# Router logits and coefficients: from TensorE matmuls to VectorE transpositions of 32x32 squares

## Chip, cores and metric

One Trainium2 chip, one of its cores. The metric is the device time of one execution in microseconds; the figure quoted is the median of the runs. One further execution is profiled, and the rows below come from that one.

## What is computed

A sequence of 1024 tokens with 256 features, for a batch of 2, goes through two layers. The first is a mixture of experts beside a shared expert; the second multiplies the result, seen as a 256x1024 matrix, by a modulated and normalised 256x256 weight. The part that matters here is the router of the first layer:

```python
gate_in = concat([full_agg, hp_agg, wp_agg], -1)       # means over token segments
gate_logits = gate_in @ gate_w + gate_b                # [2, 4]
mod = silu(time_cond) @ time_w + time_b                # [2, 8]
scale, shift = split(mod, 2, -1)
gate_scores = softmax(gate_logits * (1 + scale) + shift)
topk_w, topk_i = top_k(gate_scores, 2)
w_be = ...                                             # the two weights, normalised, by expert
for e in range(4):
    y = gelu(x @ ew1[e] + eb1[e]) @ ew2[e] + eb2[e]
    out = out + w_be[:, e] * mask[e] * y               # masks drop a token segment
out = out + gelu(x @ sw1 + sb1) @ sw2 + sb2            # shared expert
```

So the router needs two contractions over the features, which lie on the 128 partitions (12 numbers for each batch), then some arithmetic on two partitions, and then its coefficients on all 128 partitions again (18 numbers for each batch), because they scale rows of the feature-major accumulators.

## The kernel before, in words

**Steps and chunks.** The work of the first layer is a list of 12 steps `t` (the shared expert for four half-batches, then two experts for each of two batches, each in two halves). A step has 8 chunks `j` of 128 hidden units, and n = 8t + j counts them. Each matrix product is three matmuls on operands split in a high and a low part (`product`, L788 to L791): two such products make the hidden chunk (`first(n)`, into `hid`), two its share of the output (`second(n-3, c)`, into `mlp`; the lag of 3 chunks is `LAG`). ScalarE takes GELU of a hidden chunk (L532), VectorE splits the result in `h_hi` (L749) and `h_lo` (L751), and TensorE uses them three chunks later. Rings of four `hid` banks, three `gelu` and four `h` buffers tie the engines together.

**Order written by hand.** Each engine runs one instruction stream in program order. What isn't the chunk's own work is hung on a chunk by a table named `after`: on TensorE at L857, on ScalarE at L515, on VectorE at L728. An entry (t, j) is issued behind the chunk's own instructions on VectorE and ScalarE, and ahead of them on TensorE. Weight splitting (`low_weights`) comes last in a chunk.

**The router.** VectorE sums tokens by segment (`sum_tokens`, L564; groups 0 to 3 at chunks (1,0), (1,1), (1,5), (1,7)) into `seg_sum`, and finishes `silu` at (1,4). GpSimd has combined the gate weights in `seg_w` long before. TensorE's `logits` (L793), ahead of chunk (2,2), makes 6 small matmuls of `seg_sum` with `seg_w` and 2 of `silu` with `time_w`, in full fp32, so that each shows twice in the trace. VectorE copies the 12 numbers of each batch from PSUM at (2,1) (`copy_logits`, L585). GpSimd computes the probabilities (L395 to L407), VectorE picks the top two at (2,4) (`pick_top`, L589), which sets `top_ready`. From that SyncE reads the expert numbers and starts loading that expert's weights (L304 to L322), and GpSimd makes the coefficients (L410 to L428) and puts them on a diagonal (`coef_diag`, L430, with the identity `ident2`). TensorE's `spread_coef` (L809), ahead of (3,1), multiplies a block of ones by that diagonal, so that every partition gets all 36 numbers; VectorE copies them and makes the expert biases at (3,0) (`copy_coef`, L594). ScalarE adds those biases from chunk (3,3) on (`add_biases`, L475), and splits the first expert's weights from chunk (2,6) on (`high_weights`, L486, which waits for the load).

**The queues.** GpSimd makes the identity and `ones` first of all (L362 to L376), then constants. ScalarE waits for the identity before a first small GELU that brings in its table (L449), and TensorE waits for it behind its 8 warm-up matmuls (L863). TensorE's `bank_read` (L855) makes the second layer of steps 2 and 3 wait until VectorE has copied logits and coefficients out of the bank that it is about to overwrite.

Of the kernel before, what the change touches and what calls it, by code (L numbers as in the profile page):

```python
# [8 lines left out]
ALU = mybir.AluOpType  # L9
ACT = mybir.ActivationFunctionType  # L10
AX_X = mybir.AxisListType.X
AX_XY = mybir.AxisListType.XY

P = 128
# [6 lines left out]
B, L, D, E, H = 2, 1024, 256, 4, 1024  # L21
R = L // D
RH = R // 2
DC = D // P
# [3 lines left out]
SLOTS = 2  # L28
SEG = 3
# [3 lines left out]
GROUPS = 2 * B  # L33
COEF = SLOTS * SEG + SEG * E
LOADS = 1 + B * SLOTS

# [23 lines left out]

SQ = 32
QUARTERS = P // SQ
# [34 lines left out]
def build(nc, xt, w1s, w1e, w2s, w2e, b1e, small, mod_it, mod_oi, cond_rep, squares, out):  # L97
    with ExitStack() as ctx:
        def sb(name, shape, dt=F32):
            return ctx.enter_context(nc.sbuf_tensor(name, shape, dt))  # L100

        def sem(name):
            return ctx.enter_context(nc.semaphore(name))
# [18 lines left out]
        seg_sum = sb("seg_sum", [P, SEG, DC, B])  # L122
        avg_w = sb("avg_w", [P, AGG, DC, E])
        seg_w = sb("seg_w", [P, SEG, DC, E])
        silu_t = sb("silu_t", [P, DC, B])
        silu_e = sb("silu_e", [P, DC, B])
        silu = sb("silu", [P, DC, B])
        base_e = sb("base_e", [P, E])
        lg = sb("lg", [B, 3 * E])
        lt = sb("lt", [B, 8, E])  # L130
# [3 lines left out]
        rt = sb("rt", [B, 8, SLOTS])  # L134
        ident2 = sb("ident2", [B, B])
        iota_e = sb("iota_e", [B, E])
        seg_mask = sb("seg_mask", [B, 2, E])
        coef_row = sb("coef_row", [B, COEF])
        coef_diag = sb("coef_diag", [B, B, COEF])
        coef = sb("coef", [P, B, COEF])  # L140
        bias_t = sb("bias_t", [P, B, SEG, E])
# [19 lines left out]
        rows_lo = sb("rows_lo", [P, IC, HALF], F32R)  # L161
        ident = sb("ident", [P, P])
        warm = sb("warm", [P, P])
        table_warm = sb("table_warm", [P, 1])
        ones = sb("ones", [B, P])

        hid = [ctx.enter_context(nc.psum_tensor(f"hid{n}", [P, HALF], F32)) for n in range(HID_RING)]
        mlp = [[ctx.enter_context(nc.psum_tensor(f"mlp{q}{c}", [P, HALF], F32)) for c in range(DC)] for q in range(2)]
# [12 lines left out]
        dve_step = sem("dve_step")  # L181
        ident_ready = sem("ident_ready")
        warm_ready = sem("warm_ready")
        consts_ready = sem("consts_ready")
# [10 lines left out]
        silu_ready = sem("silu_ready")  # L195
        seg_w_ready = sem("seg_w_ready")
        seg_sum_ready = sem("seg_sum_ready")
        router_in_psum = sem("router_in_psum")
        logits_ready = sem("logits_ready")
        prob_ready = sem("prob_ready")  # L200
        top_ready = sem("top_ready")
        diag_ready = sem("diag_ready")
        coef_in_psum = sem("coef_in_psum")
        coef_ready = sem("coef_ready")
# [12 lines left out]
        acc_ready = sem("acc_ready")  # L217
# [6 lines left out]
        y_ready = sem("y_ready")  # L224
# [52 lines left out]
        def of_small(name, pattern=None, parts=P, **sizes):  # L277
            at = sm[0:parts, SMALL_AT[name]]
            return at if pattern is None else at.rearrange(pattern, **sizes)
# [73 lines left out]
        def _(pool):  # L353
            chain = [0]

            def link(ins):
                chain[0] += 1
                ins.then_inc(pool_step, 1)
                pool.wait_ge(pool_step, chain[0])

            g = nc.gpsimd
            link(g.memset(ident[:], 0.0))  # L362
            g.affine_select(out=ident[:], in_=ident[:], compare_op=ALU.not_equal, fill=1.0, base=0,
                            pattern=[[-1, P]], channel_multiplier=1).then_inc(ident_ready, 1)
            g.memset(ones[:], 1.0)
            g.memset(base_e[:], EULER)
# [7 lines left out]
            g.memset(prob[:], -1.0).then_inc(consts_ready, 1)  # L374
            pool.wait_ge(ident_ready, 1)
            g.tensor_copy(ident2[:], ident[0:B, 0:B])  # L376

# [7 lines left out]
            for a, tokens in enumerate((L, L - (WRIST - HEAD), L - HEAD)):  # L385
                last = g.tensor_scalar(avg_w[:, a], gate_w[:, a], 1.0 / tokens, None, ALU.mult)
# [30 lines left out]
            link(g.tensor_scalar(rt[:, 4:6], rt[:, 4:6], 1.0, None, ALU.add))  # L417
            by_slot = coef_row[:, 0:SLOTS * SEG].rearrange("b (s g) -> b s g", g=SEG)
            by_expert = coef_row[:, SLOTS * SEG:].rearrange("b (g e) -> b g e", e=E)
            g.tensor_tensor(by_slot[:, :, 0], rt[:, 2], rt[:, 4], ALU.mult)  # L420
# [5 lines left out]
            link(g.tensor_tensor(by_expert[:, 2], lt[:, 0], lt[:, 1], ALU.add))  # L426
            link(g.tensor_tensor(by_expert[:, 0], by_expert[:, 2], seg_mask[:, 0], ALU.mult))
            link(g.tensor_tensor(by_expert[:, 1], by_expert[:, 2], seg_mask[:, 1], ALU.mult))  # L428
            for b in range(B):
                last = g.tensor_scalar(coef_diag[:, b], coef_row[:], ident2[:, b:b + 1], None, ALU.mult)  # L430
            last.then_inc(diag_ready, 1)

# [5 lines left out]
            for b in range(B):  # L438
                last = g.tensor_tensor(mod_p[:, b], mod_p[:, b], mod_p[:, b], ALU.mult)
# [6 lines left out]
        def _(act):  # L446
            act.dma_start(w1_raw[:, 0:1], w1s[:, 0:1]).then_inc(sw1_landed[0], 16)
            act.dma_start(sm[:], small).then_inc(small_landed, 16)
            act.wait_ge(ident_ready, 1)  # L449
            nc.scalar.activation(table_warm[:], ident[:, 0:1], ACT.Gelu_apprx_tanh)  # L450

# [102 lines left out]
        def _(dve):  # L554
            chain = [0]

            def link(ins):
                chain[0] += 1
                ins.then_inc(dve_step, 1)
                dve.wait_ge(dve_step, chain[0])  # L560
# [23 lines left out]

            def copy_logits(_):  # L585
                dve.wait_ge(router_in_psum, 1)
                v.tensor_copy(lg[:], mlp[0][0][0:B, 0:3 * E]).then_inc(logits_ready, 1)

# [4 lines left out]

            def copy_coef(_):  # L594
                dve.wait_ge(coef_in_psum, 1)
                v.tensor_copy(coef[:].rearrange("p b k -> p (b k)"), mlp[1][0][:, 0:B * COEF]).then_inc(coef_ready, 1)
                dve.wait_ge(coef_ready, 1)
                eb2 = of_small("eb2", "p (c e) -> p c e", c=DC)
                for c in range(DC):
                    link(v.tensor_tensor(bias_t[:], coef[:, :, SLOTS * SEG:].rearrange("p b (g e) -> p b g e", e=E),  # L600
                                         eb2[:, c, :].unsqueeze(1).unsqueeze(1).to_broadcast([P, B, SEG, E]), ALU.mult))
                    v.tensor_reduce(bias[:, c], bias_t[:], AX_X, ALU.add).then_inc(bias_ready, 1)
                    dve.wait_ge(bias_ready, c + 1)
# [103 lines left out]
            def scale_low(n):  # L707
                dve.wait_ge(h_scaled, n - HC * T_LAST + 1)
                for s, _, _, i0, i1 in pieces(1):
# [19 lines left out]
                     (0, 4): [(low_w2, 2)], (0, 5): [(low_x, 1)], (0, 7): [(low_w2, 3)],  # L729
                     (1, 0): [(sum_tokens, 0)], (1, 1): [(sum_tokens, 1)], (1, 4): [(silu_of_cond, 0), (low_x, 2)],  # L730
                     (1, 5): [(sum_tokens, 2)], (1, 6): [(low_x, 3)], (1, 7): [(sum_tokens, 3)],
                     (2, 1): [(copy_logits, 0)], (2, 4): [(pick_top, 0)], (3, 0): [(copy_coef, 0)],
                     (4, 4): [(scale_mod, 0)], (4, 5): [(high_mod, 0)], (4, 6): [(low_mod, 0)],
# [49 lines left out]
        def _(pe):  # L783
# [8 lines left out]

            def logits(_):  # L793
                pe.wait_ge(seg_sum_ready, 1)
                pe.wait_ge(seg_w_ready, 1)
                pe.wait_ge(silu_ready, 1)
                pe.wait_ge(acc_ready, DC)
                time_w = of_small("time_w", "p (c e) -> p c e", c=DC)
                to = mlp[0][0]
                for a in range(SEG):  # L800
                    for c in range(DC):
                        nc.tensor.matmul(to[0:B, 0:E], seg_sum[:, a, c], seg_w[:, a, c],  # L802
                                         start=(a + c == 0), stop=(a == SEG - 1 and c == DC - 1))
                for c in range(DC):
                    last = nc.tensor.matmul(to[0:B, E:3 * E], silu[:, c], time_w[:, c],  # L805
                                            start=(c == 0), stop=(c == DC - 1))
                last.then_inc(router_in_psum, 1)

            def spread_coef(_):  # L809
                pe.wait_ge(diag_ready, 1)  # L810
                pe.wait_ge(acc_ready, DC * 2)
                nc.tensor.matmul(mlp[1][0][:, 0:B * COEF], ones[:], coef_diag[:].rearrange("b c k -> b (c k)"),  # L812
                                 start=True, stop=True).then_inc(coef_in_psum, 1)

            def second_last(n, r):
# [26 lines left out]
            def conv(k):  # L842
# [3 lines left out]
                for o in range(DC):  # L846
                    os = slice(o * P, (o + 1) * P)
                    for i in range(IC):
# [5 lines left out]

            bank_read = {2: (logits_ready, 1), 3: (coef_ready, 1), 9: (y_ready, DC)}  # L855

            after = {(2, 2): [(logits, 0)], (3, 1): [(spread_coef, 0)],  # L857
                     (9, 1): [(conv, 0)], (10, 6): [(conv, 1)]}
            EXPERT_LOADS = [(3, j) for j in (2, 3, 4, 5)]

            pe.wait_ge(warm_ready, 1)
            warm_up(WARM_UPS)
            pe.wait_ge(ident_ready, 1)  # L863

# [177 lines left out]
```

## Time and profile before

| | us |
|---|---|
| median of 3 runs (272.09, 272.42, 272.09) | 272.09 |
| the profiled execution | 272.13 |
| its span in the profile | 270.3 |
| outside the span | 1.83 |

| engine | busy us | share of the span |
|---|---|---|
| TensorE matmuls (PE) | 266.4 | 99% |
| TensorE weight loads (PEld) | 226.9 | 84% |
| VectorE (DVE) | 185.1 | 68% |
| ScalarE (ACT) | 114.8 | 42% |
| GpSimd (POOL) | 23.1 | 9% |

A share of busy time is a mean over the whole span; an engine is shown busy from the start of an instruction to its modelled end, so that overlapping matmuls count once. What is decisive at a place is which wait ends last there.

### The profile page before, as it was taken

How to read it: one execution, taken by the hardware profiler on the slowest of the kernel's cores; microseconds unless marked ns; L12 is line 12 of the kernel's file. 1: busy time of each engine (PE TensorE's matmuls, PEld its weight loads, DVE VectorE, ACT ScalarE, POOL GpSimd, SP SyncE). 2: the span in 40 equal slices, each digit the busy share in tenths (PEclk: the TensorE clock that was granted, in tenths of full speed). 3: DMA queues.
4: the chain of work that ended last, by engine and by line, in shares of the span. 5: the costliest groups of instructions: out<-in, count | busy, mean ns of one | idle time of the engine just before them, and what ended most of it. 6: DMA issues, size and time to landing. Idle time of an engine off the chain costs nothing.

```text
span 270.3 us, 3829 instructions
## 1 busy us (share of the span) xinstructions
PE 266.4 (99%) x1294; PEld 226.9 (84%) x1294; DVE 185.1 (68%) x390; ACT 114.8 (42%) x211; POOL 23.1 (9%) x63
## 2 busy tenths in 40 slices
PE   8999999999999999999999999999999999999995
PEld 7788888788788888888888888889999988888995
DVE  3796789463698479866559557558989476538365
ACT  4673332222556564445453523247623331276650
POOL 4400000248700000000100000000000000000000
PEclk9999999999999999999999999999999999999999
DMA  6860000004404401340000421310020300140404
GB/s 213 254 276 2 0 1 0 2 1 140 173 2 155 158 0 22 139 156 2 2 2 2 156 85 75 116 45 2 2 80 19 139 2 2 80 158 2 155 4 155
DMA packets 8384, 20.17 MB, mean 75 GB/s; under 512 B 1568, under 2 KB 4384, under 8 KB 7328
## 3 DMA queue, kind: packets, MB, share of 16 engines
q1 hardware_dynamic: 7920, 19.42, 20.5%
q8 instruction: 23, 0.38, 0.5%
q10 hardware_dynamic: 432, 0.30, 0.3%
q14 instruction: 9, 0.07, 0.1%
HBM read 15.52 MB, written 4.19 MB: 73 GB/s over the span
## 4 chain that ended last, share of the span: by engine, by line
PE 99%; DVE 0%; issue 0%
PE hid L789 16%; PE hid L790 16%; PE hid L791 16%; PE mlp L791 16%; PE mlp L790 16%; PE mlp L789 16%; PE hid L786 1%; PE hid L903 0%; PE hid L908 0%; DVE acc L778 0%; PE hid L905 0%; PE mlp L802 0%; PE mlp L812 0%; DVE warm L716 0%; PE mlp L805 0%
## 5 line engine op out<-in xcount | busy, mean ns | idle before, releaser
L532 ACT ACTIVATE gelu<-hid,b 128x512 f32<-128x512 f32 x64 | 44.2, 690 | 93.6 <-PE hid L791 93.5
L749 DVE CAST h_hi<-gelu 128x512 fp32r<-128x512 f32 x88 | 37.5, 426 | 61.3 <-ACT gelu L532 60.9
L789 PE MATMUL hid<-x_hi,w_hi 128*128 128x512 f32 (+1 forms) x190 | 72.3, 381 | 0.0
L790 PE MATMUL hid<-x_lo,w_hi 128*128 128x512 f32 (+1 forms) x190 | 71.9, 378 | 0.0
L791 PE MATMUL hid<-x_hi,w_lo 128*128 128x512 f32 (+1 forms) x190 | 71.8, 378 | 0.0
L789 PE MATMUL mlp<-h_hi,w_hi 128*128 128x512 f32 (+1 forms) x176 | 66.4, 377 | 0.0
L791 PE MATMUL mlp<-h_hi,w_lo 128*128 128x512 f32 (+1 forms) x176 | 66.4, 377 | 0.0
L790 PE MATMUL mlp<-h_lo,w_hi 128*128 128x512 f32 (+1 forms) x176 | 66.3, 377 | 0.0
L751 DVE TENSOR_TENSOR h_lo<-gelu,h_hi 128x512 fp32r<-128x512 f32 x88 | 61.6, 700 | 3.0
L789 PEld LDWEIGHTS hid<-x_hi,w_hi 128*128 128x128 f32 x190 | 35.7, 188 | 6.7 <-DVE w_lo L677 0.5
L791 PEld LDWEIGHTS hid<-x_hi,w_lo 128*128 128x128 f32 x190 | 35.7, 188 | 6.2
L790 PEld LDWEIGHTS hid<-x_lo,w_hi 128*128 128x128 f32 x190 | 35.7, 188 | 6.0
L532 ACT ACTIVATE gelu<-hid,sm 128x512 f32<-128x512 f32 x32 | 22.0, 688 | 41.3 <-PE hid L791 41.2
L790 PEld LDWEIGHTS mlp<-h_lo,w_hi 128*128 128x128 f32 x176 | 33.0, 188 | 5.7
L789 PEld LDWEIGHTS mlp<-h_hi,w_hi 128*128 128x128 f32 x176 | 33.0, 188 | 5.7
L791 PEld LDWEIGHTS mlp<-h_hi,w_lo 128*128 128x128 f32 x176 | 33.0, 188 | 5.6
L670 DVE SCALAR_TENSOR_TENSOR acc<-mlp,coef,acc 128x170 f32<-128x170 f32 (+2 forms) x58 | 15.9, 339 | 0.0
L711 DVE SCALAR_TENSOR_TENSOR h_lo<-gelu,coef,h_hi 128x170 fp32r<-128x170 f32 (+1 forms) x24 | 8.0, 390 | 10.1 <-ACT h_hi L508 10.1
L702 DVE TENSOR_TENSOR w_lo<-w_raw,w_hi 128x512 fp32r<-128x512 f32 x16 | 11.8, 737 | 0.1
L494 ACT ACTIVATE w_hi<-w_raw 128x512 fp32r<-128x512 f32 x16 | 10.0, 623 | 4.3 <-DMA w_raw<-in_w1e_dram 4.3
L482 ACT ACTIVATE acc<-acc,bias 128x170 f32<-128x170 f32 (+2 forms) x32 | 11.0, 393 | 0.0
L704 DVE TENSOR_TENSOR w_lo<-w_raw,w_hi 128x512 fp32r<-128x512 f32 x16 | 10.9, 684 | 0.0
(140 smaller groups left out, 197.7 us busy)
## 6 DMA issues: line engine op xcount, KB each, us to landing
w_raw<-in_w1e_dram SPq DMA_DIRECT2D x4, 1024.0 KB, 4.8
w_raw<-in_w2e_dram SPq DMA_DIRECT2D x4, 1024.0 KB, 4.9
squares_dram<-turned SPq DMA_DIRECT2D x4, 512.0 KB, 2.6
acc<-in_xt_dram SPq DMA_DIRECT2D x3, 512.0 KB, 7.5
rows<-squares_dram SPq DMA_DIRECT2D x12, 128.0 KB, 2.9
out_dram<-acc SPq DMA_DIRECT2D x6, 256.0 KB, 2.1
w_raw<-in_w1s_dram SPq DMA_DIRECT2D x3, 256.0 KB, 4.4
w_raw<-in_w2s_dram SPq DMA_DIRECT2D x1, 768.0 KB, 5.8
```

What stands on the lines that cost most here:

```text
L482: last = nc.scalar.activation(to, to, ACT.Identity, bias=bias[:, c, b, s:s + 1])
L494: last = nc.scalar.activation(w1_hi[:, u, q], w1_raw[:, q], ACT.Copy)
L532: nc.scalar.activation(gelu[:, n % G_RING], hid_bank(n)[:], ACT.Gelu_apprx_tanh, bias=by).then_inc(gelu_ready, 1)
L670: last = v.scalar_tensor_tensor(out=to, in0=of, scalar=coef[:, b, k:k + 1], in1=to, op0=ALU.mult, op1=ALU.add)
L702: v.tensor_tensor(w1_lo[:, u, q], w1_raw[:, q], w1_hi[:, u, q], ALU.subtract).then_inc(w1_ready, 1)
L704: v.tensor_tensor(w2_lo[:, u, q], w2_raw[:, q], w2_hi[:, u, q], ALU.subtract).then_inc(w2_ready, 1)
L711: last = v.scalar_tensor_tensor(out=of_block(h_lo[:, n % H_RING], i0, i1), in0=of_block(gelu[:, n % G_RING], i0, i1), scalar=coef[:, B - 1 ...
L749: v.tensor_copy(h_hi[:, n % H_RING], gelu[:, n % G_RING]).then_inc(h_hi_ready, 1)
L751: v.tensor_tensor(h_lo[:, n % H_RING], gelu[:, n % G_RING], h_hi[:, n % H_RING], ALU.subtract).then_inc(h_ready, 1)
L789: nc.tensor.matmul(to, s_hi, m_hi, start=first, stop=False)
L790: nc.tensor.matmul(to, s_hi, m_lo, start=False, stop=False)
L791: return nc.tensor.matmul(to, s_lo, m_hi, start=False, stop=final)
```

## The change

The logits' contraction over partitions is done on VectorE. `share_logits` at (1,7) multiplies on every partition (4 products) and sums what lies on the same partition (2 reductions). `sum_logits` at (2,0) transposes 32x32 squares, reduces along the row, transposes the four quarters of 32 partitions into one, and reduces again: 7 instructions, of which 5 are transpositions. The coefficients are spread in `spread_coef` at (3,0): one transposition, one copy that repeats each number 32 times, and 4 transpositions that write the four quarters. TensorE's `logits` and `spread_coef`, their two waits of `bank_read` and the identity are gone; GpSimd zeroes three padded tiles instead of making the identity, and no longer makes the diagonal. Some entries move: `sum_tokens` 0, 1, 2, 3 from (1,0), (1,1), (1,5), (1,7) to (0,6), (1,0), (1,1), (1,5); `pick_top` from (2,4) to (2,3); the biases (`make_bias`) from (3,0) to (3,1). The first GELU waits for `warm` and not for the identity.

```diff
+            g.memset(logit_p[:], 0.0)
+            g.memset(logit_q[:], 0.0)
+            g.memset(coef_row[:], 0.0)
-            link(g.memset(ident[:], 0.0))
-            g.affine_select(out=ident[:], ...).then_inc(ident_ready, 1)
-            g.memset(ones[:], 1.0)
...
-            pool.wait_ge(ident_ready, 1)
-            g.tensor_copy(ident2[:], ident[0:B, 0:B])
...
-            for b in range(B):
-                last = g.tensor_scalar(coef_diag[:, b], coef_row[:], ident2[:, b:b + 1], None, ALU.mult)
-            last.then_inc(diag_ready, 1)
+            g.tensor_tensor(by_expert[:, 1], ...).then_inc(coef_row_ready, 1)
...
-            act.wait_ge(ident_ready, 1)
-            nc.scalar.activation(table_warm[:], ident[:, 0:1], ACT.Gelu_apprx_tanh)
+            act.wait_ge(warm_ready, 1)
+            nc.scalar.activation(table_warm[:], warm[:, 0:1], ACT.Gelu_apprx_tanh)
...
+            def share_logits(_):
+                dve.wait_ge(consts_ready, 1)
+                dve.wait_ge(seg_sum_ready, 1)
+                dve.wait_ge(seg_w_ready, 1)
+                dve.wait_ge(silu_ready, 1)
+                time_w = of_small("time_w", "p (c e) -> p c e", c=DC)
+                for b in range(B):
+                    v.tensor_tensor(gate_p[:, b], seg_w[:].rearrange("p a c e -> p (a c) e"),
+                                    seg_sum[:, :, :, b].rearrange("p a c -> p (a c)").unsqueeze(2).to_broadcast([P, SEG * DC, E]),
+                                    ALU.mult)
+                    last = v.tensor_tensor(time_p[:, b], time_w, silu[:, :, b].unsqueeze(2).to_broadcast([P, DC, 2 * E]), ALU.mult)
+                link(last)
+                v.tensor_reduce(logit_p[:, :, 0:E], gate_p[:].rearrange("p b k e -> p b e k"), AX_X, ALU.add)
+                link(v.tensor_reduce(logit_p[:, :, E:NUM_LOGIT], time_p[:].rearrange("p b k e -> p b e k"), AX_X, ALU.add))
+
+            def sum_logits(_):
+                link(v.transpose(logit_t[:].rearrange("p b s -> p (b s)"), logit_p[:].rearrange("p b s -> p (b s)")))
+                link(v.tensor_reduce(logit_q[:, 0:B], logit_t[:], AX_X, ALU.add))
+                for q in range(QUARTERS):
+                    last = v.transpose(logit_row[:, q], logit_q[SQ * q:SQ * (q + 1)])
+                link(last)
+                v.tensor_reduce(lg[:], logit_row[0:B].rearrange("b q k -> b k q")[:, 0:NUM_LOGIT], AX_X, ALU.add).then_inc(logits_ready, 1)
...
+            def spread_coef(_):
+                dve.wait_ge(coef_row_ready, 1)
+                link(v.transpose(coef_col[:], coef_row[:]))
+                link(v.tensor_copy(coef_wide[:], coef_col[:, 0:B].unsqueeze(2).to_broadcast([SQ, B, SQ])))
+                for q in range(QUARTERS):
+                    last = v.transpose(coef[SQ * q:SQ * (q + 1)].rearrange("p b s -> p (b s)"), coef_wide[:].rearrange("p b s -> p (b s)"))
+                last.then_inc(coef_ready, 1)
...
-                     (1, 0): [(sum_tokens, 0)], (1, 1): [(sum_tokens, 1)], (1, 4): [(silu_of_cond, 0), (low_x, 2)],
-                     (1, 5): [(sum_tokens, 2)], (1, 6): [(low_x, 3)], (1, 7): [(sum_tokens, 3)],
-                     (2, 1): [(copy_logits, 0)], (2, 4): [(pick_top, 0)], (3, 0): [(copy_coef, 0)],
+                     (0, 6): [(sum_tokens, 0)], (1, 0): [(sum_tokens, 1)], (1, 1): [(sum_tokens, 2)],
+                     (1, 4): [(silu_of_cond, 0), (low_x, 2)], (1, 5): [(sum_tokens, 3)], (1, 6): [(low_x, 3)],
+                     (1, 7): [(share_logits, 0)], (2, 0): [(sum_logits, 0)],
+                     (2, 3): [(pick_top, 0)], (3, 0): [(spread_coef, 0)], (3, 1): [(make_bias, 0)],
...
-            bank_read = {2: (logits_ready, 1), 3: (coef_ready, 1), 9: (y_ready, DC)}
+            bank_read = {9: (y_ready, DC)}
-            after = {(2, 2): [(logits, 0)], (3, 1): [(spread_coef, 0)],
-                     (9, 1): [(conv, 0)], (10, 6): [(conv, 1)]}
+            after = {(9, 1): [(conv, 0)], (10, 6): [(conv, 1)]}
...
             warm_up(WARM_UPS)
-            pe.wait_ge(ident_ready, 1)
```

## Rows read from the trace of the kernel before

**Rows 1.** The page's span and its first part: busy us (share of the span) xinstructions.

```profile
span 270.3 us, 3829 instructions
PE 266.4 (99%) x1294; PEld 226.9 (84%) x1294; DVE 185.1 (68%) x390; ACT 114.8 (42%) x211; POOL 23.1 (9%) x63
```

**Rows 2.** The page's chain that ended last, shares of the span by engine.

```profile
PE 99%; DVE 0%; issue 0%
```

**Rows 3.** The waits: who waited for whom, us in total, times, longest us.

```profile
PE hid L786 <- DVE warm L716: 1.0, 1, 1.0
...
ACT gelu L532 <- PE hid L791: 134.8, 88, 4.9
```

**Rows 4.** Windows, PE alone: stretch, its length, busy us (xinstructions), granted clock, DMA.

```profile
46.48:49.20 2.72, 2.72 (x14) 1.00 0.02 6
49.20:52.62 3.42, 3.42 (x30) 1.00 0.00 0
52.62:68.94 16.32, 16.32 (x74) 1.00 0.26 91
68.94:72.22 3.28, 3.28 (x16) 1.00 0.48 194
```

**Rows 5.** Timeline of PE around the logits: start us, us, instruction.

```profile
50.33 0.39 PE L791 MATMUL mlp<-h_hi,w_lo 128*128 128x512 f32 x1
50.65 0.44 PE L802 MATMUL mlp<-seg_w,seg_sum 128*2 128x4 f32 x12
...
51.13 0.50 PE L789 MATMUL hid<-x_hi,w_hi 128*128 128x512 f32 x1
```

**Rows 6.** Timeline of PE around the spreading of the coefficients.

```profile
70.39 0.41 PE L812 MATMUL mlp<-coef_diag,ones 2*128 2x36 f32 x2
70.73 0.50 PE L789 MATMUL hid<-x_hi,w_hi 128*128 128x512 f32 x1
```

**Rows 7.** Timeline of DVE: chunks (0,7), (1,7), (2,0), (2,1); idle before in brackets.

```profile
22.99 0.43 DVE L749 CAST h_hi<-gelu 128x512 fp32r<-128x512 f32 x1 [1.56 <-ACT gelu L532]
...
45.82 1.33 DVE L573 TENSOR_REDUCE run_sum<-acc 128x2 f32<-128x340 f32 x3
...
47.93 0.69 DVE L751 TENSOR_TENSOR h_lo<-gelu,h_hi 128x512 fp32r<-128x512 f32 x1
50.19 0.43 DVE L749 CAST h_hi<-gelu 128x512 fp32r<-128x512 f32 x1 [1.56 <-ACT gelu L532]
...
51.26 0.15 DVE L587 COPY lg<-mlp 2x12 f32<-2x12 f32 x1
```

**Rows 8.** DVE by line and shape: xcount, busy us, mean ns, idle before.

```profile
L630 DVE STREAM_TRANSPOSE turned<-acc 128x512 f32<-128x512 f32 x8 | 5.5, 702 | 0.1
...
L573 DVE TENSOR_REDUCE run_sum<-acc 128x2 f32<-128x340 f32 x10 | 4.7, 500 | 0.0
...
L600 DVE TENSOR_TENSOR bias_t<-coef,sm 128x24 f32<-128x24 f32 x2 | 0.4, 183 | 0.1
L602 DVE TENSOR_REDUCE bias<-bias_t 128x6 f32<-128x24 f32 x2 | 0.4, 179 | 0.1
```

**Rows 9.** Timelines of POOL and DVE: from the logits to the top two.

```profile
56.90 0.76 POOL L407 TENSOR_SCALAR prob<-lt,rt 2x4 f32<-2x4 f32 x1
...
57.40 0.74 DVE L663 SCALAR_TENSOR_TENSOR acc<-mlp,sm,acc 128x512 f32<-128x512 f32 x1
...
60.12 0.15 DVE L591 MAX8 top<-prob 2x8 f32<-2x8 f32 x1
...
66.54 0.19 POOL L428 TENSOR_TENSOR coef_row<-coef_row,seg_mask 2x4 f32<-2x4 f32 x1
```

**Rows 10.** Timelines of ACT, DVE and PE: the first expert's weights and what follows them.

```profile
68.64 0.63 ACT L494 ACTIVATE w_hi<-w_raw 128x512 fp32r<-128x512 f32 x1 [4.26 <-DMA w_raw<-in_w1e_dram]
...
70.42 1.41 DVE L751 TENSOR_TENSOR h_lo<-gelu,h_hi 128x512 fp32r<-128x512 f32 x1
...
74.94 0.39 PE L789 MATMUL mlp<-h_hi,w_hi 128*128 128x512 f32 x1
...
78.96 0.61 ACT L482 ACTIVATE acc<-acc,bias 128x170 f32<-128x170 f32 x2
```

More of the change, by code:

```diff
@@ L34 @@
 COEF = SLOTS * SEG + SEG * E
+SQ = 32
+NUM_LOGIT = 3 * E
 LOADS = 1 + B * SLOTS
@@ L55 @@
 PARTS = [(0, 0, RH, 6), (0, RH, RH, 7), (1, 0, RH, 10)]
-SQ = 32
 QUARTERS = P // SQ
@@ L128, in build @@
         base_e = sb("base_e", [P, E])
-        lg = sb("lg", [B, 3 * E])
+        lg = sb("lg", [B, NUM_LOGIT])
+        gate_p = sb("gate_p", [P, B, SEG * DC, E])
+        time_p = sb("time_p", [P, B, DC, 2 * E])
+        logit_p = sb("logit_p", [P, B, SQ])
+        logit_t = sb("logit_t", [P, B, SQ])
+        logit_q = sb("logit_q", [P, SQ])
+        logit_row = sb("logit_row", [SQ, QUARTERS, SQ])
         lt = sb("lt", [B, 8, E])
@@ L134, in build @@
         rt = sb("rt", [B, 8, SLOTS])
-        ident2 = sb("ident2", [B, B])
         iota_e = sb("iota_e", [B, E])
         seg_mask = sb("seg_mask", [B, 2, E])
-        coef_row = sb("coef_row", [B, COEF])
-        coef_diag = sb("coef_diag", [B, B, COEF])
-        coef = sb("coef", [P, B, COEF])
+        coef_row = sb("coef_row", [SQ, SQ])
+        coef_col = sb("coef_col", [SQ, SQ])
+        coef_wide = sb("coef_wide", [SQ, B, SQ])
+        coef = sb("coef", [P, B, SQ])
         bias_t = sb("bias_t", [P, B, SEG, E])
@@ L161, in build @@
         rows_lo = sb("rows_lo", [P, IC, HALF], F32R)
-        ident = sb("ident", [P, P])
         warm = sb("warm", [P, P])
         table_warm = sb("table_warm", [P, 1])
-        ones = sb("ones", [B, P])
         hid = [ctx.enter_context(nc.psum_tensor(f"hid{n}", [P, HALF], F32)) for n in range(HID_RING)]
@@ L181, in build @@
         dve_step = sem("dve_step")
-        ident_ready = sem("ident_ready")
         warm_ready = sem("warm_ready")
@@ L197, in build @@
         seg_sum_ready = sem("seg_sum_ready")
-        router_in_psum = sem("router_in_psum")
         logits_ready = sem("logits_ready")
@@ L201, in build @@
         top_ready = sem("top_ready")
-        diag_ready = sem("diag_ready")
-        coef_in_psum = sem("coef_in_psum")
+        coef_row_ready = sem("coef_row_ready")
         coef_ready = sem("coef_ready")
@@ L361, in _ @@
             g = nc.gpsimd
-            link(g.memset(ident[:], 0.0))
-            g.affine_select(out=ident[:], in_=ident[:], compare_op=ALU.not_equal, fill=1.0, base=0,
-                            pattern=[[-1, P]], channel_multiplier=1).then_inc(ident_ready, 1)
-            g.memset(ones[:], 1.0)
+            g.memset(logit_p[:], 0.0)
+            g.memset(logit_q[:], 0.0)
+            g.memset(coef_row[:], 0.0)
             g.memset(base_e[:], EULER)
@@ L417, in _ @@
             link(g.tensor_scalar(rt[:, 4:6], rt[:, 4:6], 1.0, None, ALU.add))
-            by_slot = coef_row[:, 0:SLOTS * SEG].rearrange("b (s g) -> b s g", g=SEG)
-            by_expert = coef_row[:, SLOTS * SEG:].rearrange("b (g e) -> b g e", e=E)
+            by_slot = coef_row[0:B, 0:SLOTS * SEG].rearrange("b (s g) -> b s g", g=SEG)
+            by_expert = coef_row[0:B, SLOTS * SEG:COEF].rearrange("b (g e) -> b g e", e=E)
             g.tensor_tensor(by_slot[:, :, 0], rt[:, 2], rt[:, 4], ALU.mult)
@@ L426, in _ @@
             link(g.tensor_tensor(by_expert[:, 2], lt[:, 0], lt[:, 1], ALU.add))
-            link(g.tensor_tensor(by_expert[:, 0], by_expert[:, 2], seg_mask[:, 0], ALU.mult))
-            link(g.tensor_tensor(by_expert[:, 1], by_expert[:, 2], seg_mask[:, 1], ALU.mult))
-            for b in range(B):
-                last = g.tensor_scalar(coef_diag[:, b], coef_row[:], ident2[:, b:b + 1], None, ALU.mult)
-            last.then_inc(diag_ready, 1)
+            g.tensor_tensor(by_expert[:, 0], by_expert[:, 2], seg_mask[:, 0], ALU.mult)
+            g.tensor_tensor(by_expert[:, 1], by_expert[:, 2], seg_mask[:, 1], ALU.mult).then_inc(coef_row_ready, 1)
             pool.wait_ge(mod_landed, 48)
@@ L583, in silu_of_cond @@
                 v.tensor_tensor(silu[:], silu_e[:], cond_col, ALU.mult).then_inc(silu_ready, 1)
-            def copy_logits(_):
-                dve.wait_ge(router_in_psum, 1)
-                v.tensor_copy(lg[:], mlp[0][0][0:B, 0:3 * E]).then_inc(logits_ready, 1)
+            def share_logits(_):
[19 more added lines that the diff above has]
+                v.tensor_reduce(lg[:], logit_row[0:B].rearrange("b q k -> b k q")[:, 0:NUM_LOGIT], AX_X, ALU.add).then_inc(logits_ready, 1)
             def pick_top(_):
@@ L592, in pick_top, with make_bias @@
                 v.max_index(top_i[:], top[:], prob[:]).then_inc(top_ready, 1)
-            def copy_coef(_):
-                dve.wait_ge(coef_in_psum, 1)
-                v.tensor_copy(coef[:].rearrange("p b k -> p (b k)"), mlp[1][0][:, 0:B * COEF]).then_inc(coef_ready, 1)
+            def spread_coef(_):
[5 more added lines that the diff above has]
+                last.then_inc(coef_ready, 1)
+            def make_bias(_):
                 dve.wait_ge(coef_ready, 1)
@@ L599, in copy_coef @@
                 for c in range(DC):
-                    link(v.tensor_tensor(bias_t[:], coef[:, :, SLOTS * SEG:].rearrange("p b (g e) -> p b g e", e=E),
+                    link(v.tensor_tensor(bias_t[:], coef[:, :, SLOTS * SEG:COEF].rearrange("p b (g e) -> p b g e", e=E),
                                          eb2[:, c, :].unsqueeze(1).unsqueeze(1).to_broadcast([P, B, SEG, E]), ALU.mult))
@@ L791, in product @@
                 return nc.tensor.matmul(to, s_lo, m_hi, start=False, stop=final)
[L793 to L813, printed above, removed]
             def second_last(n, r):
```

## The prediction

> **What bounds the kernel now.** I read the page first: PE is busy for 266.4 of 270.3 us, with four other engines far below [rows 1], and the chain that ended last runs over PE for 99% [rows 2]. A busy PE could still be one that crawls, so I turn to the waits. PE has a single recorded wait, 1.0 us for the tile that its warm-up reads, while ScalarE waits 134.8 us in total for PE's hidden chunks [rows 3]. The windows settle it: with nothing in its way a chunk (12 matmuls of 512 columns) takes PE 2.72 us, and the six chunks from 52.62 to 68.94 take 16.32 us, which is 6 x 2.72 to the hundredth, at a granted clock of 1.00 [rows 4]. So in these steps PE issues at a fixed pace, and its pace sets the end. Only work that PE itself does, or a wait that reaches PE, can move the time.
>
> **What leaves PE.** The chunk into which the logits are put takes 3.42 us, the one with the coefficients 3.28 us [rows 4]. Against 2.72 that is 0.70 + 0.56 = 1.26 us. The timeline shows what this consists of. After the matmul at 50.33, the next start would be due 2.72/12 = 0.227 us later, at 50.56; the small ones start at 50.65, the next large one at 51.13, and it takes 0.50 us where others take 0.39 [rows 5]. So 0.48 us is the small matmuls' own slot, and 0.22 us is the gap ahead of them and the refilling behind. For the coefficients the slot is 70.73 - 70.39 = 0.34 us [rows 6]. If gap and refilling belonged to something that stays, the gain would be 0.48 + 0.34 = 0.82 us: that is its lower end. I take 1.26 us, since none of the neighbouring chunks shows such a gap. An upper end above 1.26 needs another PE wait that goes: the wait for the identity behind the warm-up is taken out, but the only PE wait listed is another one [rows 3], so I cost that at nothing; the two waits of bank_read never appear there either.
>
> **What VectorE takes on.** Prices for small instructions: a reduction of 24 elements takes 0.179 us, one of 340 takes 0.500 us, thus about 0.155 us plus 1.02 ns an element; a product of 24 takes 0.183 us; a linked step has some 0.05 us ahead of it (0.1 us for two) [rows 8]. Transpositions are known at 512 columns alone, 0.702 us [rows 8]. Their lower end is a small reduction's 0.18 us, their upper end the full 0.702 us whatever the size. I take the same slope and what it leaves as fixed part: 0.18 us plus 1.02 ns a column, which is 0.215 us for 32 and 0.247 us for 64, nearer the lower end because those tiles are 8 to 16 times smaller. Instructions that aren't linked overlap: three reductions of 0.500 us stand in 1.33 us [rows 7, 8], so each start comes 0.085 us before the end of the one ahead.
> - share_logits: four products 0.48, two reductions 0.31, two links 0.10: 0.9 us.
> - sum_logits: 0.247 + a reduction of 64, 0.22 + four transpositions of 32, 0.605 + a reduction of 48, 0.204 + three links 0.15: 1.43 us.
> - spread_coef: 0.215 + a copy of 64, 0.22 + four transpositions of 64, 0.73 + two links 0.10: 1.27 us.
>
> Together 3.6 us, against two copies that go. With the upper end for every transposition and no overlap, sum_logits is 5 x 0.702 + 0.42 + 0.15 = 4.1 us.
>
> The four quarter transpositions write, or read, another block of 32 partitions each time. The Trainium skill (VectorE: DVE Perf Modes, section on two Vector instructions with no wait between them) says that an instruction whose operand starts in another quarter of the partitions than the last one's is held until all earlier ones have finished. No row of before shows such a change of quarter. By that rule the two groups of four take 3 x 0.085 = 0.26 us more each, sum_logits 1.7 us and spread_coef 1.5 us, and the kernel's time stays what it is.
>
> **Why that costs nothing.** At (2,0) VectorE ends h_lo at 48.62 and has 1.56 us free until 50.19 [rows 7]; 1.43 us fits. Should it not fit, h_lo is late, and the next question is who waits for it: PE uses the h of chunk 15 at the end of the stretch with the logits, 52.62 [rows 4], and that of chunk 16 one chunk later, at 55.34, 6.7 us after it was done; with PE 0.70 us ahead 6.0 us are left. So 4.1 us fits as well. At (1,7) 0.9 us takes the place of sum_tokens, 1.33 us and more [rows 7]. (0,6) gets a sum_tokens of five reductions, about three of 0.500 and two small ones, some 1.5 us, into the 1.56 us that VectorE idles ahead of (0,7) [rows 7]. At (3,0) 1.27 us takes the place of a copy and four small instructions of 0.18 us [rows 8]; those four now cost their 0.9 us at (3,1).
>
> **Queues that it is moved past.** Logits would be ready at 48.6 + 1.43 = 50.0 instead of 51.41 (51.26 + 0.15 [rows 7]). GpSimd's chain from there to the end of the probabilities lasts 57.66 - 51.41 = 6.25 us [rows 9], so they are there at 56.3. pick_top at (2,3) comes behind the addition at 57.40, which with PE 0.70 us ahead starts at 56.7 and ends at 57.4 [rows 9]; so it waits for nothing. It sat at 60.12 before [rows 9]: top_ready comes 2.7 to 2.8 us earlier. SyncE's loads and GpSimd's coefficients hang on that alone and move with it. The first expert's weights, for which ScalarE idled 4.26 us until 68.64 [rows 10], land near 65.9, while ScalarE arrives 0.70 us earlier: its wait falls to about 2.2 us. That wait was hidden from PE: h_lo of chunk 23 was ready at 70.42 + 1.41 = 71.83 and used at 74.94 [rows 10], 3.1 us later. The cover becomes 3.1 + 2.75 - 1.26 = 4.6 us. The gain there buys nothing, but the change doesn't lean on it either. The biases at (3,1) are needed when ScalarE comes to them at 78.96, now 77.7 [rows 10]; Behind the h_lo that ended at 71.83 VectorE has two times a weight splitting, an h_hi and an h_lo (0.69 + 0.43 + 0.69, by the same shapes in rows 7), spread_coef and make_bias: 71.83 + 3.62 + 1.27 + 0.9 = 77.6 at worst, 74.9 if it moves with the weights. GpSimd's zeroed tiles and the missing identity lie in the first 2 us, ahead of anything that PE waits for.
>
> **Sum.** 272.13 (the profiled execution: span 270.3 plus 1.83 around it) - 0.70 - 0.56 + 0 = 270.87; the median of the runs is 0.04 lower. I say 270.85 us, 0.46% faster. A measurement of this kernel tells about 0.2%, 0.54 us, from no change.
>
> **Rivals.**
> 1. PE only looks like the bound, and something behind it sets the pace, so that 1.26 us is given back as a wait: 272.1 us. For it speaks that matmul busy time is a modelled one. The Trainium skill (Perfetto Trace Analysis, Identifying the Most-Contended Engine) says that TensorE is to be judged by its weight loads' share, not by matmul busy time; by that share, 84% [rows 1], PE would have room. Against it: ScalarE waits for PE in 88 of its chunks' starts [rows 3], and six chunks in a row keep 2.72 us exactly [rows 4]. Chance 0.04.
> 2. VectorE comes late at chunks 23 to 25. GpSimd's long products (they start after the coefficients, 66.73 [rows 9], now near 64.0) run beside VectorE, whose h_lo took 1.41 us there instead of 0.69 [rows 7, 10]; they now meet other chunks' work, with spread_coef and make_bias in line. For PE to wait, VectorE must lose more than the 4.6 us. If that happens, a small part of it reaches PE: 0.3 to 1.2 us, giving 271.2 to 272.1. Chance 0.06, two thirds of it still faster.
> 3. Slower: the logits come so late that the weights do. PE waits once chunk 23's h_lo is later than 73.68, that is once top_ready is later than 60.53 + 3.1 - 1.26 = 62.4, or the logits later than 62.4 - 0.4 - 6.25 = 55.7. sum_logits would need 7.1 us for that, and 8.4 us to make the kernel slower than before. If each of its seven instructions took the 1.41 us of the slowest VectorE row here [rows 10], the logits would come at 48.6 + 9.9 = 58.5, PE would stand 2.8 us, and the time be 272.13 - 1.26 + 2.8 = 273.7 us. Against it stands that even 0.702 us for each transposition gives 4.1 us. Chance 0.03.
>
> **Numbers.** The forecast has 0.87. Faster: 0.87 + 0.04 from rival 2 = 0.91. Same: rival 1's 0.04 and 0.02 from rival 2 = 0.06. Slower: 0.03. The range's upper end holds the smaller gain, 272.13 - 0.82 = 271.3, and the mild part of rival 2: 271.5. Its lower end is the forecast less 0.4, about the 0.33 us by which the runs of before differ: 270.4.
>
> **What the profile after would show.** Right: PE with 18 matmuls fewer, 1276; the two stretches of rows 4 that took 3.42 and 3.28 us at 2.72; still one PE wait; VectorE near 188.4 us busy; transpositions of 32 and 64 columns at 0.2 to 0.25 us; the top two near 57.4; ScalarE's wait for the first expert's weights near 2.2 us. Wrong: a PE wait for h_lo between 50 and 80 us (rivals 2 and 3), or a PE without the small matmuls whose chunks take longer than 2.72 us (rival 1). If the quarter transpositions follow each other without overlap, the rule on held instructions applies.

## The result, and the profile after

The changed kernel takes 270.91 us (median of 6 runs, 270.69 to 271.20) against 272.16 us before; the ratio is 0.9952, with a 95% interval of 0.9942 to 0.9962. That is 1.25 us faster; 1.26 were forecast. The page of the kernel after begins so:

```profile
span 269.0 us, 3805 instructions
PE 265.1 (99%) x1276; PEld 226.4 (84%) x1276; DVE 190.4 (71%) x407; ACT 114.8 (43%) x211; POOL 23.1 (9%) x60
```

PE has the 18 matmuls fewer and is still busy for 99% [rows 1]. Where the time came from is read in PE's timeline (start us, us, instruction), from one chunk's first product for mlp to the next, over the stretches of [rows 4]:

```profile
49.09 0.39 PE L815 MATMUL mlp<-h_hi,w_hi 128*128 128x512 f32 x1
...
50.22 0.39 PE L817 MATMUL mlp<-h_hi,w_lo 128*128 128x512 f32 x1
50.45 0.39 PE L815 MATMUL hid<-x_hi,w_hi 128*128 128x512 f32 x1
...
51.81 0.39 PE L815 MATMUL mlp<-h_hi,w_hi 128*128 128x512 f32 x1
...
68.13 0.39 PE L815 MATMUL mlp<-h_hi,w_hi 128*128 128x512 f32 x1
...
70.85 0.39 PE L815 MATMUL mlp<-h_hi,w_hi 128*128 128x512 f32 x1
...
73.57 0.39 PE L815 MATMUL mlp<-h_hi,w_hi 128*128 128x512 f32 x1
```

The chunk that held the logits takes 51.81 - 49.09 = 2.72 us where it took 3.42; the six behind it 16.32 us as before; the one that held the coefficients 70.85 - 68.13 = 2.72 us where it took 3.28. At 50.22 and 50.45, where the logits stood [rows 5], two large matmuls follow each other at the usual 0.23 us. Followed from chunk to chunk, the changed kernel is 0.11 us ahead up to the first of these stretches (49.09 against 49.20), 0.81 us behind it, and 1.37 us from the end of the second (70.85 against 72.22) to the last step (240.55 against 241.92). So the two stretches are the only places where PE's chunks gain. The 0.11 us was there at the first product for mlp (11.01 against 11.12); the profiled executions differ by more than that among themselves up to this point, as the last section shows.

The waits (us in total, times, longest) list no new one for PE; ScalarE's for the first expert's weights fell from 4.26 us [rows 10] to 2.7:

```profile
ACT w_hi L490 <- DMA w_raw<-in_w1e_dram: 2.7, 1, 2.7
...
PE hid L812 <- DVE warm L741: 1.0, 1, 1.0
...
DVE top L608 <- POOL prob L406: 0.2, 1, 0.2
```

What VectorE took on is in its timeline (start, us, instruction, idle before in brackets):

```profile
48.46 0.24 DVE L599 STREAM_TRANSPOSE logit_t<-logit_p 128x64 f32<-128x64 f32 x1
48.73 0.22 DVE L600 TENSOR_REDUCE logit_q<-logit_t 128x2 f32<-128x64 f32 x1
48.98 0.84 DVE L602 STREAM_TRANSPOSE logit_row<-logit_q 32x32 f32<-32x32 f32 x4
49.86 0.23 DVE L604 TENSOR_REDUCE lg<-logit_row 2x12 f32<-2x48 f32 x1
50.08 0.43 DVE L775 CAST h_hi<-gelu 128x512 fp32r<-128x512 f32 x1
...
57.52 0.16 DVE L608 MAX8 top<-prob 2x8 f32<-2x8 f32 x1 [0.18 <-POOL prob L406]
...
57.79 0.15 DVE L609 FIND_INDEX8 top_i<-top,prob 2x8 uint32<-2x8 f32 x1
...
64.14 3.21 DVE L777 TENSOR_TENSOR h_lo<-gelu,h_hi 128x512 fp32r<-128x512 f32 x1
...
68.57 1.41 DVE L777 TENSOR_TENSOR h_lo<-gelu,h_hi 128x512 fp32r<-128x512 f32 x1
...
71.56 0.19 DVE L615 STREAM_TRANSPOSE coef_col<-coef_row 32x32 f32<-32x32 f32 x1
71.78 0.18 DVE L616 COPY coef_wide<-coef_col 32x64 f32<-32x64 f32 x1
72.00 0.98 DVE L618 STREAM_TRANSPOSE coef<-coef_wide 32x64 f32<-32x64 f32 x4
```

sum_logits runs from 48.46 to 50.09 and fills the room of 1.56 us [rows 7] to the last: the next h_hi starts at 50.08, without idle time and, with the whole kernel 0.11 us earlier at that point, as it did before at 50.19. Two things stand there that before did not: h_lo of chunk 22 takes 3.21 us, and the top two wait 0.18 us for GpSimd. Neither shows in PE.

### The profile page after: what moved, and what is told of

It reads as the page before. It is cut to its first block, busy times and chain, and to the rows that moved or that the text cites. A ratio compares the mean times of both kernels' runs of the same rounds, so it can differ in the third digit from the quotient of the medians.

```text
span 269.0 us, 3805 instructions
## 1 busy us (share of the span) xinstructions
PE 265.1 (99%) x1276; PEld 226.4 (84%) x1276; DVE 190.4 (71%) x407; ACT 114.8 (43%) x211; POOL 23.1 (9%) x60
## 4 chain that ended last, share of the span: by engine, by line
PE 99%; DVE 0%; issue 0%
PE hid L815 16%; PE hid L816 16%; PE hid L817 16%; PE mlp L817 16%; PE mlp L816 16%; PE mlp L815 16%; PE hid L812 1%; PE hid L905 0%; PE hid L910 0%; DVE acc L804 0%; PE hid L907 0%; DVE warm L741 0%
## 5 line engine op out<-in xcount | busy, mean ns | idle before, releaser
L777 DVE TENSOR_TENSOR h_lo<-gelu,h_hi 128x512 fp32r<-128x512 f32 x88 | 64.1, 729 | 3.0
L727 DVE TENSOR_TENSOR w_lo<-w_raw,w_hi 128x512 fp32r<-128x512 f32 x16 | 10.9, 684 | 0.1
L729 DVE TENSOR_TENSOR w_lo<-w_raw,w_hi 128x512 fp32r<-128x512 f32 x16 | 10.9, 684 | 0.0
```

Source lines behind the costliest of these rows:

```text
L727: v.tensor_tensor(w1_lo[:, u, q], w1_raw[:, q], w1_hi[:, u, q], ALU.subtract).then_inc(w1_ready, 1)
L729: v.tensor_tensor(w2_lo[:, u, q], w2_raw[:, q], w2_hi[:, u, q], ALU.subtract).then_inc(w2_ready, 1)
L777: v.tensor_tensor(h_lo[:, n % H_RING], gelu[:, n % G_RING], h_hi[:, n % H_RING], ALU.subtract).then_inc(h_ready, 1)
```

## The experiments

All times below are medians; the kernel before ran beside each, at 272.12 to 272.21 us.

**One block back at a time.** The logits back on TensorE, with the copy out of PSUM at (2,1) and the top two at (2,4):

```diff
-                     (1, 7): [(share_logits, 0)], (2, 0): [(sum_logits, 0)],
-                     (2, 3): [(pick_top, 0)], ...
+                     (2, 1): [(copy_logits, 0)],
+                     (2, 4): [(pick_top, 0)], ...
...
-            bank_read = {9: (y_ready, DC)}
-            after = {(9, 1): [(conv, 0)], ...
+            bank_read = {2: (logits_ready, 1), 9: (y_ready, DC)}
+            after = {(2, 2): [(logits, 0)], (9, 1): [(conv, 0)], ...
```

> The changed kernel with the logits back on TensorE (its 8 small matmuls ahead of chunk (2,2), the copy out of PSUM at (2,1), the top two at (2,4)); the coefficients stay on VectorE. My theory (each block costs PE what its chunk is longer): the chunk with the logits takes 3.42 us again, the one at (3,1) stays at 2.72, the time is 270.91 + 0.70 = 271.6 us. Rival (the gain came from the router's result being earlier): the whole gain goes, 272.1 us, although only one block is back.

Measured: 271.64 us (ratio to before 0.9982, 0.9973 to 0.9991). PE's timeline:

```profile
49.23 0.39 PE L820 MATMUL mlp<-h_hi,w_hi 128*128 128x512 f32 x1
...
50.68 0.45 PE L833 MATMUL mlp<-seg_w,seg_sum 128*2 128x4 f32 x12
...
51.16 0.50 PE L820 MATMUL hid<-x_hi,w_hi 128*128 128x512 f32 x1
...
52.65 0.39 PE L820 MATMUL mlp<-h_hi,w_hi 128*128 128x512 f32 x1
```

From product to product the chunk takes 52.65 - 49.23 = 3.42 us, as before; the coefficients alone bring 272.18 - 271.64 = 0.54 us, 0.56 expected.

The coefficients back on TensorE, the logits on VectorE:

```diff
-            g.tensor_tensor(by_expert[:, 1], ...).then_inc(coef_row_ready, 1)
+            for b in range(B):
+                last = g.tensor_scalar(coef_diag[:, b], coef_row[0:B, 0:COEF], ident2[:, b:b + 1], None, ALU.mult)
+            last.then_inc(diag_ready, 1)
...
-                dve.wait_ge(coef_row_ready, 1)
-                link(v.transpose(coef_col[:], coef_row[:]))
...
+                dve.wait_ge(coef_in_psum, 1)
+                v.tensor_copy(coef[:, :, 0:COEF], mlp[1][0][:, 0:B * COEF].rearrange("p (b k) -> p b k", b=B)).then_inc(coef_ready, 1)
...
-            bank_read = {9: (y_ready, DC)}
-            after = {(9, 1): [(conv, 0)], ...
+            bank_read = {3: (coef_ready, 1), 9: (y_ready, DC)}
+            after = {(3, 1): [(spread_coef, 0)], (9, 1): [(conv, 0)], ...
```

> The changed kernel with the coefficients spread by TensorE again (diagonal on GpSimd, one small matmul ahead of chunk (3,1), copy out of PSUM at (3,0)); the logits stay on VectorE. My theory: the chunk with it takes 3.28 us again, the one at (2,2) 2.72, the time is 270.91 + 0.56 = 271.5 us. Rival (earlier router result is the gain): nothing lost, 270.9 us, because the top two are as early as in the changed kernel.

Measured: 271.42 us (0.9971, 0.9961 to 0.9982).

```profile
67.98 0.39 PE L822 MATMUL mlp<-h_hi,w_hi 128*128 128x512 f32 x1
...
69.43 0.41 PE L829 MATMUL mlp<-coef_diag,ones 2*128 2x36 f32 x2
69.76 0.50 PE L822 MATMUL hid<-x_hi,w_hi 128*128 128x512 f32 x1
...
71.26 0.39 PE L822 MATMUL mlp<-h_hi,w_hi 128*128 128x512 f32 x1
```

That chunk takes 71.26 - 67.98 = 3.28 us again. The logits alone bring 272.18 - 271.42 = 0.76 us, 0.70 expected. The two parts together make 1.30 us, against 1.25 us for both at once: within the scatter they add up. The rival, that the router's earlier result is the gain, has the wrong order: this kernel has the early top two and still lost 0.5 us.

**What in a block costs.** Only the waits:

```diff
+            def wait_logits(_):
+                pe.wait_ge(seg_sum_ready, 1)
+                pe.wait_ge(seg_w_ready, 1)
+                pe.wait_ge(silu_ready, 1)
+                pe.wait_ge(acc_ready, DC)
+            def wait_coef(_):
+                pe.wait_ge(coef_row_ready, 1)
+                pe.wait_ge(acc_ready, DC * 2)
...
-            bank_read = {9: (y_ready, DC)}
+            bank_read = {2: (logits_ready, 1), 3: (coef_ready, 1), 9: (y_ready, DC)}
-            after = {(9, 1): [(conv, 0)], ...
+            after = {(2, 2): [(wait_logits, 0)], (3, 1): [(wait_coef, 0)], (9, 1): [(conv, 0)], ...
```

> The changed kernel with TensorE's waits of before (four ahead of (2,2), two ahead of (3,1), and the two ahead of the second layer of steps 2 and 3) but without any of the small matmuls; all the awaited things are ready long before. My theory (gap and refilling belong to the small matmuls): both chunks stay at 2.72 us, 270.9 us. Rival (the 0.22 us of gap and refilling at each block belong to the waits): 2.9 us for each of the two chunks, 271.3 us.

Measured: 270.95 us (0.9953, 0.9940 to 0.9967). Both chunks keep 2.72 us:

```profile
49.73 0.39 PE L815 MATMUL mlp<-h_hi,w_hi 128*128 128x512 f32 x1
...
52.45 0.39 PE L815 MATMUL mlp<-h_hi,w_hi 128*128 128x512 f32 x1
...
68.77 0.39 PE L815 MATMUL mlp<-h_hi,w_hi 128*128 128x512 f32 x1
...
71.49 0.39 PE L815 MATMUL mlp<-h_hi,w_hi 128*128 128x512 f32 x1
```

So a wait that has long been met costs PE nothing that can be seen here, and the gap and refilling belong to the small matmuls. The kernel before with its logits made twice:

```diff
-                for a in range(SEG):
+                for _ in range(2):
+                    for a in range(SEG):
+                        for c in range(DC):
...
                     for c in range(DC):
...
+                        last = nc.tensor.matmul(to[0:B, E:3 * E], silu[:, c], time_w[:, c],
...
```

> The kernel before with its 8 logit matmuls issued twice in a row (the second time writes the same numbers). My theory: the slot of the small matmuls doubles, 0.48 us more, gap and refilling are paid once: that chunk takes 3.90 us, the time is 272.16 + 0.48 = 272.64 us. Rival (the small matmuls themselves cost next to nothing, the interruption costs 0.70 us): 272.2 us.

Measured: 272.63 us (1.0016, 1.0007 to 1.0025), 0.45 us more.

```profile
49.23 0.39 PE L789 MATMUL mlp<-h_hi,w_hi 128*128 128x512 f32 x1
...
50.68 0.45 PE L803 MATMUL mlp<-seg_w,seg_sum 128*2 128x4 f32 x12
...
51.09 0.44 PE L803 MATMUL mlp<-seg_w,seg_sum 128*2 128x4 f32 x12
...
51.56 0.50 PE L789 MATMUL hid<-x_hi,w_hi 128*128 128x512 f32 x1
...
53.06 0.40 PE L789 MATMUL mlp<-h_hi,w_hi 128*128 128x512 f32 x1
```

The chunk takes 3.83 us, 0.41 more, which is the distance from the first set to the second (51.09 - 50.68). I had expected 0.48; the last 0.07 us of the slot belong to the change back to large matmuls, and are paid once. Of the 0.70 us, then, some 0.41 are matmuls (16 passes of 0.026 us) and 0.29 the interruption. For the coefficients' one matmul no run makes this division.

**How much cover there is.** The top two one chunk later, as before, and three chunks later:

```diff
-                     (2, 3): [(pick_top, 0)], ...
+                     (2, 4): [(pick_top, 0)], ...
```

> The changed kernel with one table entry moved back: the top two at (2,4) as in the kernel before. My theory: the router's result, the weights' loads and ScalarE's wait come about 2.7 us later (its idle time ahead of the first weights goes from 2.7 to about 5 us), PE waits for nothing, 270.9 us. Rival (the earlier result is part of the gain): a slower kernel, up to 272.1 us.

Measured: 271.17 us (0.9961, 0.9948 to 0.9975), no wait of PE, ScalarE's idle time 4.3 us; the top two come 2.1 us later (59.90 against 57.79), not 2.7. The interval overlaps that of the changed kernel. Of the 0.36 us between the two profiled executions (271.17 and 270.81), 0.33 lie ahead of the router: the first product for mlp starts at 11.34 us against 11.01, and from there to the last step every chunk keeps this distance. PE's first large matmuls show where it arose:

```profile
4.87 0.77 PE L905 MATMUL hid<-x_hi,w_hi 128*128 128x512 f32 x1
5.43 0.63 PE L907 MATMUL hid<-x_hi,w_lo 128*128 128x512 f32 x1
5.86 0.63 PE L905 MATMUL hid<-x_hi,w_hi 128*128 128x512 f32 x1
6.29 0.63 PE L907 MATMUL hid<-x_hi,w_lo 128*128 128x512 f32 x1
```

The last three follow each other at 0.43 us; in the changed kernel these four start at 4.81, 5.35, 5.63 and 5.97. That is in the first microseconds and untouched by the edit. For the entry at (2,6) the edit is the same with a 6.

> The changed kernel with the top two at (2,6), three chunks later. My theory (the cover of the weights' path ends where PE uses chunk 23's h, in the changed kernel 3.6 us after it is ready): top_ready comes about 7.3 us later, PE waits some 2.5 to 3.7 us for h_lo of chunk 23, 273.4 to 274.6 us. Rival (weights have more cover than that): 270.9 us.

Measured: 275.12 us (1.0082, 1.0055 to 1.0109), 4.2 us more than the changed kernel, past the upper end of what I expected. PE waits once for h_lo of chunk 23, as the theory has it, but for 2.05 us and not 2.5 to 3.7:

```profile
76.12 0.50 PE L815 MATMUL mlp<-h_hi,w_hi 128*128 128x512 f32 x1 [2.05 <-DVE h_lo L777]
```

GpSimd's products were almost over when chunk 23 came (they end at 75.06), so that its h_hi and h_lo took 0.43 and 0.69 us there, instead of 0.94 and 1.41 in the changed kernel. The rest is in PE's windows (stretch, its length, busy us (xinstructions), granted clock, DMA):

```profile
73.91:76.12 2.21, 0.17 (x1) 1.00 0.74 298
76.12:76.92 0.80, 0.80 (x3) 1.00 0.00 0
76.92:80.57 3.65, 3.65 (x10) 0.53 0.00 0
80.57:83.33 2.76, 2.76 (x14) 1.00 0.02 6
```

Behind the wait the granted clock is 0.53 for 3.65 us, in which nine matmuls start instead of sixteen (the tenth counted was still running from before): 3.65 - 9 x 0.227 = 1.6 us lost. The chunk behind the wait takes 80.57 - 76.12 = 4.45 us instead of 2.72. So of the 4.3 us between the two profiled executions (275.12 and 270.81) the wait makes 2.2, the chunk behind it 1.7, and 0.3 was there ahead of the router (71.19 against 70.85). Of the five runs the two with a mean granted clock of 1.000 took 273.5 and 273.7 us, inside the range; the three with 0.994 took 275.1 to 275.5 us. I had priced the wait and not what it does to the clock.

Four and ten transpositions of 128x512 more in VectorE's line:

```diff
             def sum_logits(_):
+                for _ in range(4):
+                    link(v.transpose(turned[:].rearrange("p q f -> p (q f)")[:, 0:HALF], acc[:, 0, 0]))
```

> The changed kernel with four linked transpositions of 128x512 more at the head of sum_logits (they write a tile that nobody reads until it is written again), some 0.74 us each, 3.0 us. My theory: logits and all behind them 3.0 us later, inside the cover of 3.6 us, 270.9 us. Rival (VectorE's added work reaches PE): up to 273.9 us.

Measured: 270.96 us (0.9956, 0.9941 to 0.9971). The four take 2.94 us, the last instruction of the top two comes at 60.34 instead of 57.79, and PE waits for nothing: h_lo of chunk 23 is ready at 72.61 and used at 73.48, 0.9 us later.

> The same with ten transpositions more, 7.4 us. My theory: 7.4 us late against a cover of 3.6 us, PE waits about 3.8 us for VectorE, 274.7 us, most of it ahead of chunk 23's second product. Rival (cover of 6 us, by the h of chunk 17 alone): 272.3 us.

Measured: 274.70 us (1.0090, 1.0075 to 1.0106), as expected. But PE's timeline shows two waits:

```profile
58.95 0.50 PE L817 MATMUL mlp<-h_hi,w_hi 128*128 128x512 f32 x1 [1.25 <-DVE h_lo L779]
...
77.41 0.50 PE L817 MATMUL mlp<-h_hi,w_hi 128*128 128x512 f32 x1 [1.83 <-DVE h_lo L779]
```

The first is for chunk 17's h, which the rival named: with 7.4 us VectorE also overran the 6 us of cover there. The second, for chunk 23's, brings the total to what the shorter cover says: around the first wait PE's chunks take 1.57 us more than usual (two chunks from 54.81 to 61.82), around the second 2.17 us (72.70 to 80.31), 3.74 in all. The clock stayed at 1.00 behind both.

**GpSimd beside VectorE.**

```diff
+            pool.wait_ge(gelu_ready, 5 * HC + 1)
             pool.wait_ge(mod_landed, 48)
```

> The changed kernel with GpSimd's long products for the second layer's norm held back until chunk (5,0) (one more wait ahead of them); needed at (5,5). In the changed kernel h_lo of chunk 22 takes 3.21 us and that of chunk 23 1.41 us beside them. My theory (these stretches come from GpSimd's products and stay inside VectorE's cover): both back at 0.69 us, similar stretches near (5,0) in their place, the time unchanged at 270.9 us. Rival (the stretches reach PE): 0.3 us or more faster, 270.6 us or less.

Measured: 271.01 us (0.9963, 0.9949 to 0.9976). VectorE's timeline, chunks 22 and 23, and then chunk (5,0):

```profile
64.22 0.72 DVE L778 TENSOR_TENSOR h_lo<-gelu,h_hi 128x512 fp32r<-128x512 f32 x1
...
68.14 0.69 DVE L778 TENSOR_TENSOR h_lo<-gelu,h_hi 128x512 fp32r<-128x512 f32 x1
...
112.72 1.55 DVE L776 CAST h_hi<-gelu 128x512 fp32r<-128x512 f32 x1 [0.36 <-ACT gelu L529]
114.31 1.66 DVE L778 TENSOR_TENSOR h_lo<-gelu,h_hi 128x512 fp32r<-128x512 f32 x1
```

The stretches go where GpSimd's products go, and the time doesn't move: VectorE's cover holds them in either place.

## Why the prediction came out

**The sum.** 0.70 + 0.56 us was read from the length of two chunks, and each part was measured alone at 0.76 and 0.54 us (by the intervals 0.49 to 1.06 and 0.24 to 0.73); the lengths of the two stretches came out to the hundredth. That the medians differ by 1.25 us, so near to 1.26, is in part luck: the interval reaches from 1.03 to 1.58 us. The lower end, 0.82 us, rested on the chance that gap and refilling stay; the waits alone cost nothing, so they went with the matmuls.

**VectorE's prices.** Transpositions took 0.24 us for 64 columns and 0.19 to 0.20 us for 32, against 0.247 and 0.215 taken; the upper end of 0.702 was far off. sum_logits took 1.63 us, not 1.43, and spread_coef 1.42 us (71.56 to 72.98), not 1.27: the four quarter transpositions don't overlap (0.84 us for four of 0.20). The Trainium skill's rule in VectorE: DVE Perf Modes (section on two Vector instructions with no wait between them), that an instruction on another quarter of the partitions is held, gave 1.7 and 1.5 us; the trace agrees. share_logits took 0.8 us (45.71 to 46.52), not 0.9. On the time all this changed nothing, as was said. One reading was off: the h that a long sum_logits makes late is that of chunk 17, not 16. Before, it was ready at 51.34 and used at 58.06, so that the cover is the same 6.7 us.

**The router's path.** Two steps missed. GpSimd needed 7.4 us from the logits (50.09) to the probabilities (57.49), not the 6.25 us taken from before, so the top two did wait, 0.18 us, where I had them wait for nothing; they came 2.6 us earlier instead of 2.7 to 2.8, and ScalarE's wait fell to 2.7 us instead of 2.2. The load has a part in that: the weights came 8.3 us behind the top two (57.94 to 66.28), against 8.1 before (60.53 to 68.64).

Where GpSimd lost 0.46 of these 1.15 us, the traces show. Its second instruction behind the logits ran, in the kernel before, while VectorE stood idle (51.41 to 53.61):

```profile
51.76 0.19 POOL L396 TENSOR_TENSOR lt<-lg,sm 2x8 f32<-2x8 f32 x1
```

In the changed kernel the chain starts earlier, beside h_hi and h_lo of chunk 17 (50.08 to 51.23):

```profile
50.64 0.65 POOL L395 TENSOR_TENSOR lt<-lg,sm 2x8 f32<-2x8 f32 x1
...
57.18 0.31 POOL L406 TENSOR_SCALAR prob<-lt,rt 2x4 f32<-2x4 f32 x1
```

This instruction takes 0.19 us in all three kernels whose logits come from TensorE, where VectorE is idle beside it, and 0.64 to 0.65 us in the eight others, where VectorE works. No run changes that alone.

VectorE is busy for 190.4 us, not 188.4: h_lo beside GpSimd's products, at 3.21 us the longest, wasn't in the sum (all h_lo together take 64.1 us, 61.6 before). That is rival 2's mechanism, and it was there; only the cover held.

**The rivals.** Rival 1 (PE only looks like the bound) falls with the two single blocks: taking work from PE moved the time by just that work. The share of weight loads, 84%, said nothing of room. It is also only half of the rule that rival 1 cites: the Trainium skill (Perfetto Trace Analysis, Identifying the Most-Contended Engine) names the share of peak arithmetic beside it. Rival 2 needed 4.6 us by my count; with the stretches the cover is 3.6 us (h_lo of chunk 23 ready at 68.57 + 1.41 = 69.98, used at 73.57), and as short for chunk 22 (ready at 64.14 + 3.21 = 67.35, used at 70.85). Four transpositions more stayed inside it, ten broke it. Rival 3 is the same path pushed further, and the run with the top two at (2,6) shows that it exists and what it costs. Its edge was put too far out: PE was to wait once sum_logits takes more than 7.1 us. With ten transpositions more it took 9.08 us (48.75 to 57.83) and PE lost 3.7 us, which puts the edge near 5.3 us by my estimate; with four more, at 4.6 us, PE lost nothing. The change, at 1.63 us, is far from it.

## What to carry to other kernels

Where one engine runs without a gap, price what leaves it by the length of the whole stretch from one regular instruction to the next, not by the instructions' own durations: here that held to 0.06 us for each block, within the scatter of the runs, and included an interruption, 0.29 us for the logits. What the other engine took on was free as long as it fitted between the work that it does for the bound engine; count that cover in time to the next use, and count it again with the stretching that a neighbouring engine brings. An earlier result was worth nothing while the wait for it was hidden, but a later one has an edge: behind it, what goes beyond the cover is paid (3.8 us expected, 3.8 measured with ten transpositions more), and in one kernel the fallen clock added 1.6 us to a wait of 2.05.

## What was not expected of the hardware

Three things. A wait of PE of 2.05 us amid dense matmuls was followed, in the profiled execution, by 3.65 us at a granted clock of 0.53, in which 512 columns take 0.43 us instead of 0.23; those are the levels of 1.2 and 2.4 GHz that the Trainium skill names (TensorE: Matmul & The Clock Gate, Part 1: The HAM clock gate). Three of the five runs of that kernel have the same mean granted clock of 0.994 and the longer time; the other two stayed at 1.000. Waits of 1.25 and 1.83 us in another kernel left the clock at 1.00. So here the same program paid behind its wait in some runs and not in others. Second, VectorE's subtraction of two 128x512 tiles took 3.21 us instead of 0.69 beside GpSimd's products, and went back to 0.72 when those were moved; GpSimd's small instructions, in turn, took longer beside VectorE's. Third, kernels that are alike up to there start their first product for mlp anywhere from 10.92 us (four transpositions more) to 11.65 us (only the waits), which is more than half of what the change gained; what decides it was not tried.
